# Constant matmuls between the first pair's steps in a graph layer on one core

## The edit

A function is added that waits for VectorE's reduction of the weights' sums (w_top_ready) and then multiplies constants into the first bank of the second ring buffer, 512 columns a time. TensorE calls it four times, with 1, 3, 9 and 1 matmuls, between steps of the first pair. Nothing reads what they write. The rest of the program is as before.

```diff
--- before.py
+++ after.py
@@ -1374,6 +1374,12 @@
                 for _ in range(n):
                     eng.matmul(ring[0][:, 0:512], ones[:, 0:P], ones[:, :], start=True, stop=True)
 
+            def keep_busy_between(n):
+
+                eng.wait_ge(w_top_ready, 1)
+                for _ in range(n):
+                    eng.matmul(ring[1][:, 0:512], ones[:, 0:P], ones[:, :], start=True, stop=True)
+
             def body(pair, has=always):
                 new, second, third = pair.at(1), pair.at(2), pair.at(3)
                 if has(0):
@@ -1453,9 +1459,13 @@
             keep_busy(3)
             set_banks(0)
             excess_main(Pair(0, 0))
+            keep_busy_between(1)
             hidden_u_main(Pair(0, 0))
+            keep_busy_between(3)
             hidden_u_tail(Pair(0, 0))
+            keep_busy_between(9)
             spread_x()
+            keep_busy_between(1)
             hidden_v(Pair(0, 0))
             set_banks(1)
             keys(Pair(0, 1))
```

## The program it belongs to

```python
mask = (adj > 0.0).astype(x.dtype)          # adj: 32 x 256 x 256
W1a, W1b = (W1[:F], W1[F:])                 # F = 64, H = 192, O = 64
xj_proj = x @ W1a
diff = x[:, :, None, :] - x[:, None, :, :]
h = jax.nn.relu(xj_proj[:, :, None, :] + diff @ W1b + b1)
hm = jnp.einsum('bjkh,bjk->bjh', h, mask)
deg = jnp.sum(mask, axis=-1)
x = _layernorm(x + hm @ W2 + deg[..., None] * b2, axis=-1)
```

## Baseline

| what | value |
|---|---|
| time, median of 3 runs (lowest to highest) | 253.57 us (251.62 to 253.88) |
| the profiled execution, span | 250.9 us |
| TensorE (PE) busy | 235.9 us, 94% of the span |
| VectorE (DVE) busy | 226.6 us, 90% |
| ScalarE (ACT) busy | 209.8 us, 84% |
| GpSimd (POOL) busy | 121.4 us, 48% |
| granted clock, 12 to 15.2 us | 1.00 |
| granted clock, 15.2 to 18.7 us | 0.79 |
| granted clock, 18.7 to 26 us | 0.50 |
| granted clock, 28 to 38 us | 1.00 |

### One profiled run, no edit

How to read it: one execution, slowest core, us unless ns; L and a number is a source line. 1 busy time by engine, 2 the same in 40 slices (tenths; PEclk the granted TensorE clock), 3 DMA queues, 4 the chain that set the end, 5 groups by cost and what they waited for, 6 DMA issues and landing times. The chain is left out here.

```text
span 250.9 us, 9244 instructions
## 1 busy us (share of the span) xinstructions
PE 235.9 (94%) x2810; PEld 188.7 (75%) x2813; DVE 226.6 (90%) x778; ACT 209.8 (84%) x572; POOL 121.4 (48%) x288
## 2 busy tenths in 40 slices
PE   7947989999999999999999999999999999998992
PEld 2524758888787878787888878887878888886761
DVE  4757699999999999999999999999999999997763
ACT  2384888989998989899899999898999989987631
POOL 1124444363645637463736364563736483576225
PEclk9985899999999999999999999999999999999998
DMA  6983003221212213131313021221310110000002
GB/s 201 357 325 106 3 4 123 70 84 30 70 54 78 73 55 96 44 107 42 106 39 107 14 74 59 64 82 47 105 44 25 43 46 0 25 24 1 3 8 63
DMA packets 10550, 18.20 MB, mean 73 GB/s; under 512 B 1296, under 2 KB 7696, under 8 KB 10512
## 3 DMA queue, kind: packets, MB, share of 16 engines
q1 hardware_dynamic: 10512, 17.73, 21.7%
HBM read 15.63 MB, written 2.10 MB: 71 GB/s over the span
## 5 line engine op out<-in xcount | busy, mean ns | idle before, releaser
L1327 PE MATMUL ring<-hot,vh 128*128 128x128 bf16 (+9 forms) x768 | 117.4, 255 | 1.3 <-ACT ring L914 1.0
L1327 PE MATMUL ring<-hot,vl 128*128 128x128 bf16 (+9 forms) x768 | 116.3, 251 | 0.0
L1796 DVE SCALAR_TENSOR_TENSOR sums<-ring,sums 128x256 f32<-128x256 f32 (+10 forms) x240 | 97.8, 428 | 4.3 <-PE ring L1327 1.9
L1327 PEld LDWEIGHTS ring<-hot,vh 128*128 128x128 f16 (+1 forms) x768 | 62.0, 104 | 23.6 <-issue 16.8
L1327 PEld LDWEIGHTS ring<-hot,vl 128*128 128x128 f16 (+1 forms) x768 | 61.9, 103 | 2.4
L661 POOL TENSOR_TENSOR vl<-vf,vh 128x384 f16<-128x384 f32 x32 | 29.7, 929 | 63.2 <-ACT vf L870 59.4
L903 ACT COPY ring<-u_sb 128x192 f32<-128x192 f32 (+8 forms) x160 | 49.3, 359 | 7.4 <-DVE sums L1796 7.4
L900 ACT COPY ring<-u_sb 128x512 f32<-128x512 f32 (+1 forms) x80 | 43.3, 559 | 0.4 <-issue 0.2
L715 POOL TENSOR_TENSOR sums<-taken,sums 128x512 f32<-128x512 f32 x16 | 20.7, 1292 | 27.1 <-ACT taken L932 27.1
L821 ACT CAST maskT<-bx 128x512 bf16<-128x512 f32 x32 | 18.5, 586 | 14.3 <-PE bx L1171 13.8
L1771 DVE TENSOR_SCALAR hot<-slotT 128x944 bf16<-128x944 f16 (+6 forms) x112 | 28.6, 280 | 0.0
(11 more groups left out here) (119 smaller groups left out, 463.7 us busy)
## 6 DMA issues: line engine op xcount, KB each, us to landing
adj_sb<-adj SPq DMA_DIRECT2D x16, 512.0 KB, 3.7
x_sb<-x_pairs SPq DMA_DIRECT2D x16, 128.0 KB, 2.3
xT_sb<-xT SPq DMA_DIRECT2D x16, 128.0 KB, 2.1
x_all<-x SPq DMA_DIRECT2D x4, 512.0 KB, 7.9
out<-o_sb SPq DMA_DIRECT2D x16, 128.0 KB, 1.7
wts<-weights SPq DMA_DIRECT2D x1, 417.0 KB, 4.8
cst_general<-general SPq DMA_DIRECT2D x1, 256.0 KB, 3.2
cst_half<-half SPq DMA_DIRECT2D x1, 137.0 KB, 3.1
```

The costliest lines, as they stand in the source:

```text
L1327: return eng.matmul(to if part == "main" else to[g * HT:g * HT + HT], values, selection, start=False, stop=final, skip_group_check=True)
L1796: eng.scalar_tensor_tensor(out=to, in0=view(pair, part, unit, piece), scalar=0.0, in1=to, op0=ALU.max, op1=ALU.add).then_inc(added[part], 1)
```

## On the chip

New time over old: 0.9942, so faster.

With the change the kernel took 251.57 us (median of 13 runs, 250.67 to 252.23), against 253.30 us (13 runs, 251.62 to 254.01) without it: a ratio of 0.9942, 95% interval 0.9923 to 0.9961, which is 1.5 us (1.0 to 2.0) less; the two medians alone differ by 1.7 us. The profiled execution has a span of 249.6 us, against 250.9 us.

What follows compares the result with a forecast made beforehand. In the first 30 us no pair in flight hides waits, and TensorE, at the lower clock, stands on the chain starting the second pair. Gains of 0.7 and about 0.6 us give 253.6 - 1.3 = 252.3 us, range 250.9 to 253.6.

Steps and rivals of the forecast that it cites:

- The total: Whole kernel: 253.6 - 1.3 = 252.3 us, range 250.9 to 253.6.
- within 1%: Whole kernel: time changes by no more than 1% either way, chance 0.77.
- The first term: First pair, spread_x and hidden_v: if the clock stays up, hidden_v ends about 0.7 us earlier.
- the last filler: Single 512-column matmul behind the spread, ahead of hidden_v: adds 0.24 us in the path.
- The second term: Behind hidden_v: second pair's set_banks, keys, mask turns and slot numbers at the upper clock level, about 0.6 us more.
- The wait for the permutation: Behind hidden_v, among the second pair's steps: 1.44 us of wait stays, so only about 0.6 us more is counted.
- The strongest way to the other side: Ahead of spread_x: clock falls nevertheless, nine fillers take 4.4 us, spread_x comes some 2 us late, time 255.5 us.
- the gain reaches the end: From vector's selection of the second pair, about 1.3 us earlier, the full pipeline carries the gain to the end.

## Review

### Why the prediction was right, and which of its terms was off

The main cause of the measured gain is that filling TensorE's long idle wait (2.15 us ahead of spread_x) puts off the fall of its clock: in the traces the granted clock from 18.7 to 21.1 us is 1.00 and not 0.50, and VectorE reaches the second pair's ranks (which it takes from the matmuls called keys) 4.49 us after the third pair's mask and not 5.32 us, 0.83 us sooner. Run again, the change gave the same 4.49 us; with the same fourteen matmuls cut from 512 to 64 columns it was 5.20 us. So up to the ranks it is the columns, not the instructions or their places. By times alone this isn't shown: with the narrow matmuls the kernel took 252.46 us, with the change 251.92 us and without 253.01 us on the same chip, and the intervals of the first two overlap.

- The total, forecast as 252.3 us or 1.3 us less, held: 251.57 us in the first timing, 1.5 us less (1.0 to 2.0), and about 1.0 us less in the second (251.92 against 253.01 us). The ratios 0.9942 and 0.9960 are within 1%, as thought likeliest. The 253.6 us that the forecast started from were a median of 3 runs; more runs of the same kernel gave 253.30, 253.01 and 253.07 us.
- The first term, 0.7 us up to the end of hidden_v, was right: counted from the mask, hidden_v ends 3.93 us behind it before and 3.11 us after the change, 0.82 us sooner. Its parts: hidden_v took 0.92 us and not 1.65, as forecast; spread_x 0.49 and not 0.80, 0.31 us against the 0.2 assumed; the 0.24 us charged for the last filler were there too, about 0.21 us by the starts of spread_x and hidden_v. But they cost nothing in the end: with the fillers of 1, 3 and 1 taken out, and only the nine left, the ranks start at the same 4.49 us. The path there had passed to VectorE, for which keys now wait 0.54 us.
- The second term, 0.6 us more behind hidden_v, is the step that failed. It took it that set_banks, keys, the mask turns and the slot numbers of the second pair would all run at the upper level. set_banks did (0.61 us, not 1.03), in time that TensorE then spent waiting. But behind it stand two waits, 0.54 us ahead of keys and 1.43 us for the permutation, and behind them the clock falls again; the mask turns and slot numbers ran largely at 0.50: from the ranks to the selection VectorE needed 7.00 us after and 7.01 us before, and 7.19 us in the second trace of the change. With fillers in both waits too the clock stayed at 1.00, the stretch took 6.16 us, and the kernel 251.03 us, 0.9923 of before (0.9904 to 0.9943). So the term exists, 0.8 us and more, but not by this change in the profiled executions. The wait for the permutation stood in the forecast and was charged as a wait only, not for what it does to the clock; the wait for VectorE ahead of keys didn't stand in it.
- So that the total came out is in part luck. The traces of the change show 0.83 us of it, and nothing for the second term. The rest has to come from differences between executions: the mean granted clock of an execution was 0.973 to 0.984 in the kernel before and 0.986 to 0.998 with the change, and with the change the 7 runs at 0.995 and above took 251.00 us on average, the other 18 about 1.0 us more. With the later waits filled as well 5 of 6 executions had such a clock, and the median was 251.03 us. So it's likely that these 7 of 25 runs keep the clock up behind hidden_v and collect the second term too; as an estimate that is 7/25 of 1.0, some 0.3 us on average, and 1.1 us with the 0.83, inside both intervals. It isn't shown: no such execution was traced, and no run set the clock by itself.
- The strongest way to the other side, that the clock falls nonetheless and the nine take 4.4 us, didn't come: they took 2.10 us, with 0.20 us of the wait left.
- That the gain reaches the end was right: from the selection to the end it is 221.2 to 221.7 us in all seven traces.

### What to carry to other kernels

Work that nothing reads can keep TensorE at its upper level for the work behind a wait, and cost nothing here where it fitted into the wait (nine matmuls of 512 columns in 2.15 us, 0.20 us left). Fill the longest wait first, and look at the next waits on the chain, since a fall of the clock can move there: here the waits of 0.54 and 1.43 us behind it held, in the traces, about as much again as the change brought. Charge a wait of TensorE twice in a forecast: for its length, and for the clock of what follows it. Ask too which engine the path passes to once TensorE is faster; here keys then waited 0.54 us for VectorE. Where times scatter by 1% and one trace is all there is, count from an event that the change can't move, such as the landing of a load, and read the mean clock of every run beside its time.

### What the hardware showed that was not expected

Where the clock falls and returns isn't fixed by the program: with the same program before, executions had mean granted clocks from 0.973 to 0.984, and times from 251.60 to 254.14 us. In two traces of the change the clock from 23 to 24 us was 0.50 in one and 1.00 in the other. In the trace with the fillers cut to 64 columns the clock was back at 1.00 from 23 to 25 us, a stretch in which TensorE was busy for 0.89 of 2 us, and fell in busy stretches behind it (0.82 from 25 to 26 us, 0.50 from 26 to 27 us): the level there goes with what went before, not with what is running. The Trainium skill, "TensorE: Matmul & The Clock Gate", section "What's actually happening", says that the warm-up varies from run to run; the spread of the mean clocks agrees.
